# Zeros written into a bin-sorted DRAM array ahead of the runs that are appended to it, and its type made FP32

### What is the reference?

```python
msg = x[col] * ew[:, None]
sums = jax.ops.segment_sum(msg, row, num_segments=n)
...
att = jnp.einsum('ehd,ehd->eh', q, k) / jnp.sqrt(jnp.float32(HEAD_DIM))
exp_att = jnp.exp(jnp.clip(att, -10.0, 10.0))
att_sum = jax.ops.segment_sum(exp_att, rows, num_segments=num_nodes)
att_norm = exp_att / (att_sum[rows] + 1e-08)
weighted_v = (att_norm[..., None] * v).reshape(-1, D_MODEL)
out = jax.ops.segment_sum(weighted_v, rows, num_segments=num_nodes)
```

### Which lines change?

Both DRAM arrays become FP32 in place of I32 (the bits are the same). SyncE's program gains `fill(j)`: one DMA that writes RUN words of zeros at word j * RUN of each of the 49 bins (the last one shorter, at the bin's end), from a zeroed part of `local_d` read once for every bin. Fills 0 and 1 are issued after the first zeros have landed and before `base_rows(0)`. In chunk k, before its runs, the program waits for fills k and k+1 and issues fill k+2, up to fill 13: 14 fills in all. The 49 runs and the pieces at the bins' ends stay as they are.

```diff
-    local_d = dram("sorted_chunk", [2, LOCAL], I32)
-    bins_d = dram("slots_by_bin", [(BINS * CAPT + P) * P], I32)
+    local_d = dram("sorted_chunk", [2, LOCAL], FP32)
+    bins_d = dram("slots_by_bin", [(BINS * CAPT + P) * P], FP32)
...
+        s_fill = [sem(f"s_fill{i}") for i in range(2)]
...
                 sp.wait_ge(s_zero, 16 * 5)
+
+                def fill(j):
+                    a, b = j * RUN, min((j + 1) * RUN, CAPT * P)
+                    sp.dma_start(bins_d[0:BINS * CAPT * P].rearrange("(b c) -> b c", b=BINS)[:, a:b],
+                                 local_d[0:1, P * P:P * P + b - a].to_broadcast([BINS, b - a]))\
+                      .then_inc(s_fill[j % 2], 16)
...
-                    sp.dma_start(local_d[k % 2, 0:P * P].rearrange("(p c) -> p c", c=P),
-                                 vT[:, k, :].bitcast(I32))\
+                    sp.dma_start(local_d[k % 2, 0:P * P].rearrange("(p c) -> p c", c=P), vT[:, k, :])\
                       .then_inc(s_loc[k % 2], 16)
                     sp.wait_ge(s_loc[k % 2], 16 * (k // 2 + 1))
                     sp.wait_ge(s_runs, k + 1)
+
+                    for j in (k, k + 1):
+                        sp.wait_ge(s_fill[j % 2], 16 * (j // 2 + 1))
+                    if (k + 2) * RUN < CAPT * P:
+                        fill(k + 2)
 
                     if k:
                         sp.wait_ge(s_cp[(k - 1) % 2], 16 * BINS * ((k - 1) // 2 + 1))
...
+                fill(0)
+                fill(1)
                 base_rows(0)
                 base_rows(1)
```

More of the change, by code:

```diff
@@ L408, in _ @@
                 for i in range(2):
-                    sp.dma_start(local_d[i, P * P:LOCAL].rearrange("(p c) -> p c", c=P), zeros[0:T, 0:P].bitcast(I32))\
+                    sp.dma_start(local_d[i, P * P:LOCAL].rearrange("(p c) -> p c", c=P), zeros[0:T, 0:P])\
                       .then_inc(s_zero, 16)
                 slots_at = bins_d.rearrange("(r c) -> r c", c=P)
-                sp.dma_start(slots_at[BINS * CAPT:BINS * CAPT + P, :], zeros[:, 0:P].bitcast(I32)).then_inc(s_zero, 16)
+                sp.dma_start(slots_at[BINS * CAPT:BINS * CAPT + P, :], zeros[:, 0:P]).then_inc(s_zero, 16)
                 sp.wait_ge(s_zero, 16 * 5)
+                def fill(j):
[3 more added lines that the diff above has]
+                      .then_inc(s_fill[j % 2], 16)
                 def base_rows(k):
@@ L522, in _ @@
                     for j in range(a, b):
-                        g.indirect_dma_start(out=vT[:, j, :].bitcast(I32), out_offset=None,
-                                             in_=bins_d.rearrange("(r c) -> r c", c=P),
+                        g.indirect_dma_start(out=vT[:, j, :], out_offset=None, in_=bins_d.rearrange("(r c) -> r c", c=P),
                                              in_offset=bass.IndirectOffsetOnAxis(nat_row[:, j:j + 1], 0))\
```

### Where does the old version spend its time?

One profiled execution on the slowest core, in us unless ns is written; L12 is line 12 of the kernel. 1 busy time (PEld: TensorE's weight loads), 2 busy tenths in 40 slices (PEclk: granted clock), 3 DMA queues, 4 the chain that ended last, 5 costly groups with the idle time before them and its releaser, 6 DMA issues. The chain is left out here.

```text
span 6356.5 us, 86825 instructions
## 1 busy us (share of the span) xinstructions
PE 2956.9 (47%) x20930; PEld 2335.3 (37%) x20930; DVE 3122.7 (49%) x8642; ACT 1827.4 (29%) x5489; POOL 3080.8 (48%) x3222
## 2 busy tenths in 40 slices
PE   4445445444445445444444445454445444445443
PEld 3223323333333333233233444444434444444442
DVE  6436445345445445444255445454545555555557
ACT  3233333332332332433442222222222222222222
POOL 2364464464464463464513555555555555555552
PEclk8556556556555556555566665666666666666666
DMA  2231231231231231232322222222222222222223
GB/s 77 54 81 47 62 82 47 64 81 47 66 80 47 67 76 49 70 78 60 71 52 78 73 76 72 76 73 75 73 75 72 73 76 73 75 73 76 72 76 55
DMA packets 200535, 437.00 MB, mean 69 GB/s; under 512 B 67123, under 2 KB 108715, under 8 KB 200076
## 3 DMA queue, kind: packets, MB, share of 16 engines
q0 software_dynamic: 153968, 371.50, 22.0%
q1 hardware_dynamic: 44540, 59.23, 3.3%
q10 hardware_dynamic: 1568, 0.72, 0.1%
HBM read 415.33 MB, written 55.69 MB: 74 GB/s over the span
## 5 line engine op out<-in xcount | busy, mean ns | idle before, releaser
L1435 POOL DMA_INDIRECT kv<-kv_table,dst_i x1611 | 1527.5, 948 | 1534.2 <-DVE wv_s L1477 905.6
L513 POOL DMA_INDIRECT got<-hk_table,dst x1563 | 1521.9, 974 | 1540.8 <-PE bank L996 852.8
L753 DVE TENSOR_TENSOR acc<-acc,bank 128x129 f32 x2187 | 635.3, 290 | 1497.6 <-remote 788.1
L1599 PE MATMUL bank<-q,ohT 128*128 x4833 | 610.7, 280 | 932.3 <-issue 672.5
L1610 PE MATMUL bank<-wv_s,oh_f 128*128 128x136 f32 x3222 | 758.6, 394 | 556.7 <-DVE wv_s L1477 420.8
L994 PE MATMUL bank<-got,oh 128*128 x2187 | 615.1, 285 | 792.4 <-issue 404.1
L1456 DVE TENSOR_TENSOR prod<-bank,kv 128x384 f32<-128x384 f32 x537 | 297.6, 554 | 1333.6 <-remote 947.8
L1610 PEld LDWEIGHTS bank<-wv_s,oh_f 128*128 128x128 f32 x3222 | 629.8, 277 | 623.0 <-DVE wv_s L1477 462.3
L1599 PEld LDWEIGHTS bank<-q,ohT 128*128 128x128 bf16 x4833 | 478.6, 121 | 1025.3 <-issue 979.8
L1097 ACT ACTIVATE oh<-away 128x384 bf16<-128x384 bf16 x733 | 383.8, 524 | 1350.4 <-remote 828.6
L1545 ACT ACTIVATE oh_f<-oh 128x384 f32<-128x384 bf16 x537 | 280.9, 523 | 1527.2 <-remote 990.6
(11 more groups left out here) (220 smaller groups left out, 3266.5 us busy)
## 6 DMA issues: line engine op xcount, KB each, us to landing
slots_by_bin<-sorted_chunk SPq DMA_DIRECT2D x637, 61.0 KB
kv<-kv_table,dst_i POOLq DMA_INDIRECT x1611
got<-hk_table,dst POOLq DMA_INDIRECT x1563
kv_table<-qkv SPq DMA_DIRECT2D x12, 512.0 KB, 2.9
hk_table<-hk POOLq DMA_DIRECT2D x6, 772.0 KB, 5.8
out<-o SPq DMA_DIRECT2D x12, 256.0 KB
sorted_chunk<-vT SPq DMA_DIRECT2D x13, 64.0 KB
slots_by_bin<-slots_by_bin SPq DMA_DIRECT2D x49, 0.5 KB
```

What stands on the lines that cost most here:

```text
L513: g.indirect_dma_start(out=got[:, (tile0[k] + t) % RING0, :], out_offset=None, in_=hk_d, in_offset=bass.IndirectOffsetOnAxis(dst0[:, k % 2 ...
L753: v.tensor_tensor(out=o, in0=o, in1=bank[5 + u % 3][:, i * W0:(i + 1) * W0], op=ALU.add)\
L1435: g.indirect_dma_start(out=kv[:, r, i, :], out_offset=None, in_=kv_d, in_offset=bass.IndirectOffsetOnAxis(dst_i[:, t:t + 1], 0))\
L1599: ins = t.matmul(bank[2 + u % 2][:, i * D:(i + 1) * D], ohT[:, u % 2, i * P:(i + 1) * P], q3[:, bass.ds(regs[0][(s + i) % REGS], 1), j * D ...
```

### How long did it take before?

| | |
|---|---|
| median of 3 runs | 6351.83 us |
| lowest, highest | 6341.2, 6358.26 us |
| profiled execution: its time, its span | 6358.26, 6356.5 us |
| PE, DVE, ACT, POOL busy | 47%, 49%, 29%, 48% |
| HBM read, written | 415.33 MB, 55.69 MB |
| mean granted TensorE clock | 0.618 |

### Faster or slower?

Change in run time: +0.52%.

| | before | after |
|---|---|---|
| median of 5 runs | 6346.13 us | 6380.05 us |
| lowest, highest | 6333.88, 6358.26 us | 6373.14, 6385.35 us |
| ratio, 95% interval | | 1.0052, 1.0036 to 1.0069 |
| profiled execution: its time, its span | 6358.26, 6356.5 us | 6325.93, 6324.0 us |
| HBM read, written | 415.33, 55.69 MB | 457.63, 97.98 MB |

The change costs 0.52%, about 33 us (23 to 44). The runs of one kernel lie up to 33 us apart, and the profiled execution of the kernel after is 47 us shorter than the shortest of its timed runs, while that of the kernel before is the longest of its own. So the difference of the two spans says nothing here; the traces are read place by place, and times are compared by medians.

The account below looks back on a forecast made before the run. The prediction took the chain of sorting and summing through VectorE, TensorE and ScalarE to bound the first stage, not transfers. Before 6352 us, plus 9 for the start, 0 for twelve later fills and the type: 6361 us, between 6335 and 6405.

Parts of the forecast that it names:

- What bounds the stage: First stage: sorting and summing through VectorE, TensorE and ScalarE sets the pace, no transfer; SyncE idles about 83 us a chunk.
- The length of a fill: Each fill of at most 3.06 MB, at 269 GB/s over 16 evenly shared engines, lasts about 11.4 us.
- The start: Before chunk 0, fills 0 and 1 take 23 us, until about 48 us; tile_bases queues behind them, rows come 9 us later.
- Twelve fills cost nothing on the path: Chunks 0 to 11: each later fill delays runs about 11 us, under 83 us slack; the ring covers slowed gathers; 0 cost.
- The strongest counter-case: Fills' long packets on the DMA engines delay gathers the sums need: 12 x 11.4 + 23 = 160 us, to 6512 us.
- The type: Both DRAM arrays as FP32 instead of I32: costs nothing.
- within 0.3%: Whole kernel: time after the change within 0.3% of the time before, chance 0.69.
- slower: Whole kernel: slower after the change by over 0.3%, chance 0.25.
- the sum: Whole kernel: 6352 + 9 = 6361 us, a difference of 0.14%, with only the kernel's start exposed.

### Why was the prediction right in its direction and too low?

**The main cause.** The fills collide with transfers that the path waits for, because each goes out as 49 packets of 62,464 bytes on only 7 of 16 DMA engines and holds these for 18 us. The two at the start hold back the first `rows` by 19.6 us and TensorE by 16.6 us; alone they cost 12 us (5 to 19). The twelve later ones hold back the gathers that the sums need next; with the first two moved out of the way they cost 18 us (11 to 25). With the same 14 fills moved to where the DMA engines idle, the kernel took 6346.91 us against 6346.99 us before. With the fills in the change's places but cut into pieces of 3,904 bytes over 16 engines, it cost 7 us (1 to 13), where the change whole cost 33 (23 to 44) and 37 (26 to 48) in its two measurements.

**What bounds the stage.** The prediction said that engines and not transfers set the pace, and that SyncE has some 83 us of slack a chunk. That held for SyncE: its waits for `hl` and `vT` stayed (646.0 and 526.1 us, from 626.1 and 455.7), and fills out of the gathers' way cost nothing.

**The length of a fill: mis-sized.** The prediction took 269 GB/s, with all 16 engines sharing evenly at 16.8 each, and got 11.4 us. Measured were 18 us, as 7 engines of 16 were busy (43.8%) at 188 GB/s. Two errors partly cancelled: 16.8 GB/s on 7 engines would have given 26 us, but a packet of 62,464 bytes in 2.43 us is 26 GB/s on its engine. The rate was read from runs whose pieces are of 3,904 bytes; the fill's shape is 49 long rows. With pieces like those the fill did reach 285 GB/s. By the rule of the Trainium skill, "DMA: Bandwidth & Descriptors", section "Why a DMA increments its semaphore by 16 and not by 1", 49 rows give 7 engines; the trace agrees.

**The start: the right mechanism, too short.** The prediction said that the first write of `tile_bases` queues behind two fills and `rows` comes 9 us late. The queueing is in the trace, but `rows` came 19.6 us late and TensorE stood 16.6 us. The term follows from the fill's length: two fills ran from 25.1 to 58.8 us instead of to 48 us. With the two fills alone the kernel cost 12 us.

**"Twelve fills cost nothing on the path": wrong, and the larger error.** The prediction let the gather ring cover any delay, since GpSimd waited 666 us for ring slots. But nine long stops late in a chunk, of 55 to 65 us, make 546 us of it, and show no lead elsewhere. Where the fill goes out, the lead was 8.7 us in the chunk that was read: gathered tiles 116 to 119 are issued just ahead of the group of sums that first needs them, since a ring slot is only freed once the sums of 16 further groups are done. Nor does a mean load of 25.7% of the engines prove room: seven of them were full for 18 us, and that outlasts the lead. In that chunk ten of the lot's recorded completion writes came by 1125.1 us and the other ten only from 1137.3 us, when the fill's last packet had ended at 1137.1 us, which fits a part of every gather lying on those seven. TensorE idled 3.1 to 9.7 us before that group in each of 11 chunks, 70.7 us in all, where it had not idled before. Ten groups later some 20 us of it were left (435.1 us over the 11 chunks, counted from TensorE's last matmuls of each chunk's sort, against 415.1). The Trainium skill, "DMA: Bandwidth & Descriptors", section "Queues, rings and completion order", states that an engine changes between queues only at the end of a packet; packets of 2.43 us in the trace, which filled 17.3 of a fill's 18.0 us on each of seven engines, are in keeping with it, but no run here separates the packets' length from the number of engines.

**The strongest counter-case.** The prediction priced fills that delay the gathers by their whole length at 160 us. The kind of loss was right, the price far too high: the gathers are not what the path waits for all the time, but at one or two groups of sums in each chunk, and most of that wait is made up.

**The type.** Said to cost nothing. With the arrays left I32 the fills cost 29 us (18 to 40), with FP32 37 us (26 to 48): no cost is shown, and one of a few us is not excluded.

**The forecast.** 6361 us, +9, with "within 0.3%" the likeliest case at 0.69, and "slower" at 0.25. It measured 6380.05 us, ratio 1.0052: slower, as the sum said in sign, by more than three times its size. The time lies within the stated range of 6335 to 6405 us by the width of that range and not by the sum, which had no term for the twelve later fills, the larger part.

### What carries over to other kernels?

Before pricing a bulk DMA, look at its shape: how many rows its slowest dimension has, how many engines these reach, and how long one packet is. A rate read from a transfer of another shape does not carry over. A wait total of the engine that feeds a ring does not prove a lead at the moment that matters: take the time from the issue of a gather to its first use at the place where the new transfer lands. Then move the bulk transfer to a stretch in which the DMA engines idle; here nothing was left of its cost (-3 us, -8 to +3).

### What did the runs show of the hardware?

- A DRAM to DRAM fill of 49 rows of 62,464 bytes ran on 7 DMA engines, a row in one packet of 2.43 us, at 188 GB/s; the same bytes as 16 x 49 pieces of 3,904 bytes ran at 285 GB/s, with 83.8% of 16 engines busy.
- Row gathers issued during such a fill landed for their user only about when it ended: in chunk 4 the fill's last packet ended at 1137.1 us and the waiting matmul started at 1138.5 us, 16.7 us after the gather had been issued, against 8.7 us in the kernel before, where nothing waited. The lot's recorded completion writes came in two parts 12 us apart; in the kernel before the last recorded one comes 1.7 us behind the last gather's issue.
